# Row maxima of an attention kernel: folded into the transposed queries by VectorE, in a new order of all parts

### What is the reference?

```python
s = jnp.einsum('bhqd,bhkd->bhqk', q, k) / np.float32(np.sqrt(PA))
mask = jnp.tril(jnp.ones((L, L), bool))
s = jnp.where(mask[None, None], s, jnp.asarray(-jnp.inf, s.dtype))
att = jax.nn.softmax(s, axis=-1)
y = jnp.einsum('bhqk,bhkd->bhqd', att, v)
```

### Which lines change?

The negated maxima are no longer added by products. The spare rows 24 to 31 of each key strip become 1.0 in place of 0.0, and `mh` writes its high and low parts at columns 24 to 31 in place of 0 to 7, so that the transpose puts them on the spare rows. A new part `qm` (four for each sequence, one for each query head of a group) reads the transposed maxima from PSUM, multiplies them by a column of 0/1 per partition and adds the result to the transposed queries in place. The 32 pick products of each sequence and the copy `mtc` are gone; `e` is one product for each strip, and waits for `qm`. The bank of `mt` is held until the last `qm`.
The lists of all engines and of the banks are new. At the start, the first input is loaded ahead of the constants, the two exponentials of the decay are a part of their own (`pxx`), `dec` is cut into six, and ScalarE splits the first weights and takes the sums of squares ahead of the 16 decay exponentials.

```diff
-                g.memset(Ks[:, :, :, 24:32], 0.0)
+                g.memset(Ks[:, :, :, 24:32], 1.0)
...
-        def mtc(i, _):
-            act.wait_ge(S["mt"], at("mt", i))
-            if i >= 1:
-                act.wait_ge(S["e"], at("e", i - 1))
-            a.activation(MT[:], bank("mt", i)[:, 0:L], ACT.Copy).then_inc(S["mtc"], 1)
...
-                v.tensor_copy(Mh[:, :, :, 0:8:2].bitcast(F32R), mneg[:]).then_inc(S["mh"], 1)
+                v.tensor_copy(Mh[:, :, :, 24:32:2].bitcast(F32R), mneg[:]).then_inc(S["mh"], 1)
...
-                v.tensor_tensor(Mh[:, :, :, 1:8:2], mneg[:], Mh[:, :, :, 0:8:2], ALU.subtract).then_inc(S["mh"], 1)
+                v.tensor_tensor(Mh[:, :, :, 25:32:2], mneg[:], Mh[:, :, :, 24:32:2], ALU.subtract).then_inc(S["mh"], 1)
+
+        def qm(i, k):
+
+            dve.wait_ge(S["mt"], at("mt", i))
+            v.scalar_tensor_tensor(QT[:, k, :], bank("mt", i)[:, 0:L], pick[:, k:k + 1], QT[:, k, :].bitcast(F32), ALU.mult,
+                                   ALU.add).then_inc(S["qm"], 1)
...
-            pe.wait_ge(S["mtc"], at("mtc", i))
+            pe.wait_ge(S["qm"], at("qm", i, (1, 3, 3)[c]))
...
-                    mm(o3, KT[strip[j], 0:P], QT[strip[j], 2 * c:2 * c + 2, :], True)
+                    last = mm(o3, KT[strip[j], 0:P], QT[strip[j], 2 * c:2 * c + 2, :], True)
                 else:
-                    mm(o3, KT[strip[j], P:L], QT[strip[j], :, P:L], True)
-            for u in range(2 if c < 2 else G):
-                for j in range(HKV):
-                    g = 2 * c + u if c < 2 else u
-                    n = L if c < 2 else P
-                    last = mm(o[j][:, u * n:(u + 1) * n], PICK(strip[j], g), MT[strip[j], L - n:], False)
+                    last = mm(o3, KT[strip[j], P:L], QT[strip[j], :, P:L], True)
...
-    tens["c_pick"] = _np.stack([(_np.arange(P) % 32) // 2 == g for g in range(G)], axis=1)
+    tens["c_pick"] = _np.stack([(_np.arange(P) % 32 - 24) // 2 == g for g in range(G)], axis=1)
```

The beginning of ScalarE's list, before and after:

```diff
-        "pex pex pex pex pex pex pex pex phi phi phi ss1 xnhi va ss1 bcx bcx bcx bcx bcx bcx ga val xp bcx bcx xnhi va fhi "
+        "pxx phi phi ss1 phi pex pex pex pex pex pex pex pex xnhi va ga bcx bcx bcx ss1 bcx bcx val fhi bcx xp fhi fhi fhi "
```

More of the change, by code:

```diff
@@ L32 @@
     yt=1, t4=1, o=1, t5=1, upb=2, downb=1, t6=1, w1=2, w2=2, h1=2, h2=2, w3=1,
-    ss1=1, xnhi=1, va=1, ga=1, val=1, xp=1, bcx=8, ss2=1, t2c=1, relu=2, ss3=1, t3c=1, qk=1, vv=1, qtc=2, ktc=1, mtc=1,
+    ss1=1, xnhi=1, va=1, ga=1, val=1, xp=1, bcx=8, ss2=1, t2c=1, relu=2, ss3=1, t3c=1, qk=1, vv=1, qtc=2, ktc=1,
     ex=12, yv=1, t4c=1, ss4=1, t5c=1, relub=2, t6hi=1, sl=2, ghi=2, ge1=2, hhi=2, ge2=2,
-    st0=1, ag0=1, xh=1, xm=1, nrm=1, xnlo=1, conv=4, m=8, yg=1, xm2=1, xa=1, e2=1, nw=14, rp=3, qs=2, mx=12, mh=2, yn=2,
+    st0=1, ag0=1, xh=1, xm=1, nrm=1, xnlo=1, conv=4, m=8, yg=1, xm2=1, xa=1, e2=1, nw=14, rp=3, qs=2, mx=12, mh=2, qm=4, yn=2,
     xa2=1, xa3=1, st1=1, ag1=1, ln1=1, st2=1, ag2=1, ln2=1, t6lo=1, gt=2, st3=1, ag3=1, ln3=1,
@@ L42 @@
     t2=(1, "t2c"), up=(1, "relu"), down=(1, "xa"), t3=(1, "t3c"), qkv=(1, "rp"), qt=(1, "qtc"), kt=(1, "ktc"), s=(4, "mx"),
-    mt=(1, "mtc"), e=(4, "ex"), pv=(1, "yv"), yt=(1, "yn"), t4=(1, "t4c"), o=(1, "xa2"), t5=(1, "t5c"), upb=(1, "relub"),
+    mt=(1, "qm"), e=(4, "ex"), pv=(1, "yv"), yt=(1, "yn"), t4=(1, "t4c"), o=(1, "xa2"), t5=(1, "t5c"), upb=(1, "relub"),
     downb=(1, "xa3"), t6=(1, "t6lo"), w1=(1, "sl"), w2=(1, "gt"), h1=(1, "ge1"), h2=(1, "ge2"), w3=(1, "ln3"))
@@ L49 @@
     PE=(
[26 rows of a table removed]
[26 rows of a table added]
     ),
     Activation=(
-        "pex pex pex pex pex pex pex pex phi phi phi ss1 xnhi va ss1 bcx bcx bcx bcx bcx bcx ga val xp bcx bcx xnhi va fhi "
-        "bcx fhi bcx fhi bcx fhi fhi bcx ss2 fhi fhi t2c val fhi ga fhi xp fhi bcx bcx bcx bcx relu relu ss3 ss1 t3c ss2 qk "
-        "vv t2c relu relu xnhi va bcx ss3 bcx bcx t3c qtc ktc qtc bcx val xp bcx qk ga bcx bcx bcx ss1 mtc ex ex ex ex xnhi "
[9 rows of a table removed]
-        "ghi ghi xnhi relub ge1 hhi qtc ktc qtc ge1 hhi va bcx ss2 ge2 val t2c ge2 relu relu mtc ss1 ex ex ex ex bcx bcx xp "
[8 rows of a table removed]
@@ L99 @@
-        "hhi ktc qtc qtc ge1 ss4 hhi t5c xnhi relub ge2 ss2 ge2 t2c mtc ss1 va ex relu ex relu ex ex bcx bcx relub bcx val ga "
[8 rows of a table removed]
+        "pxx phi phi ss1 phi pex pex pex pex pex pex pex pex xnhi va ga bcx bcx bcx ss1 bcx bcx val fhi bcx xp fhi fhi fhi "
+        "fhi bcx fhi fhi bcx fhi fhi xnhi fhi va bcx ga bcx bcx val bcx bcx xp t2c ss2 bcx bcx bcx relu relu ss1 ss3 t3c qk "
+        "xnhi vv ss2 va t2c bcx bcx bcx val ga bcx xp bcx bcx ss1 relu relu ktc qtc ss3 bcx bcx qtc t3c qk xnhi va bcx bcx ga "
[9 rows of a table added]
@@ L108 @@
+        "bcx ghi ghi val yv relu xp bcx ge1 t4c ktc qtc hhi ge1 ss4 hhi t5c qtc relu relub ge2 ge2 relub bcx bcx bcx ex ex ex "
[8 rows of a table added]
+        "ga xp ge2 ss2 ge2 t2c bcx ss1 bcx bcx bcx bcx ktc qtc qtc ss4 relu relu t5c xnhi relub va relub ga bcx bcx val ss2 "
[7 rows of a table added]
     ),
     DVE=(
-        "st0 dec m01 ag0 st0 ag0 xh xm xh plm plm plm plm plm plm plm plm plo plo plo nrm fold fold xnlo fold xm st0 ag0 conv "
[32 rows of a table removed]
+        "st0 dec ag0 st0 ag0 xh m01 dec xh dec plo dec xm dec plo dec nrm plo plm plm plm plm plm plm plm plm xnlo fold fold "
[34 rows of a table added]
@@ L143 @@
     ),
     Pool=(
-        "zero r1 r1 r1 r1 r2 xr r2 r1 r1 r2 r2 fsc fsc fsc gp fsc fsc fsc fsc fsc fsc fsc flo flo flo flo flo flo flo sq flo "
-        "zero flo flo sq r3 xr r3 xr gp xr r4 r1 r4 r2 xr r3 r2 r3 xr sq sq r1 xr r4 r4 r1 r1 r2 r2 sel sel sel sel gp r1 sel "
-        "sel sel sel r3 xr r3 xr xr sel sel sel sel sq sq r2 r1 r2 r5 r5 sqb sqb r6 r6 x1 r7 r7 r4 r4 sel sel sel sel gp r1 "
-        "r1 xr xr r3 xr r3 sel glo sel sel glo sel r2 r2 sq sq sel sel sel sel hlo hlo r8 r8 r5 r5 outp sqb sqb r6 r6 sel sel "
@@ L149 @@
-        "x1 sel sel r7 r7 r4 r4 sel sel sel sel gp r1 r1 xr xr r3 xr r3 sel glo glo sel sel sel sq sq r2 r2 hlo hlo r5 r5 r8 "
-        "r8 sqb outp sqb r6 r6 sel x1 sel sel r7 sel r7 r4 r4 sel sel sel sel r1 r1 glo glo gp sel sel sel sel xr xr r3 xr r3 "
-        "hlo r2 r2 sq hlo sq r5 r5 r8 r8 sqb outp sqb sel sel sel sel r6 r6 x1 sel sel r7 sel r7 r4 sel r4 sel sel sel sel "
-        "glo glo gp xr xr r3 xr hlo r3 r1 r1 hlo sq sq r2 r5 r2 r5 r8 r8 sel sel sel sel outp sqb sel sel sel sel sqb sel sel "
@@ L153 @@
-        "sel r6 sel r6 x1 r7 r7 r4 r4 r5 r5 glo glo sqb r1 r1 hlo gp hlo xr xr r3 xr r3 sq sq r2 r8 r2 r8 sel sel sel sel "
-        "outp sqb sel sel sel sel r6 r6 x1 sel r7 sel r7 r4 sel r4 sel glo glo hlo hlo r5 r5 gp xr xr r3 xr r8 r3 r8 sq sq "
-        "outp r2 sqb r2 sel sel sel sel sqb r1 r1 sel sel r6 sel r6 sel x1 r7 r7 r4 r4 sel sel sel sel glo glo hlo hlo r5 r5 "
-        "r1 r1 gp xr xr r3 xr r3 r8 sq r8 sq outp r2 r2 sel sel sel sel sqb sqb sel sel sel sel r6 r6 x1 sel sel r7 r4 r7 r4 "
@@ L157 @@
-        "sel sel glo glo r5 r5 r1 r1 hlo gp hlo xr xr r3 xr r3 sq sq r2 r8 r2 r8 sel sel sel sel outp sqb sel sel sel sel sqb "
-        "sel sel sel r6 sel r6 x1 r7 r7 r4 r4 glo glo r5 r5 hlo gp hlo sqb xr r3 xr r3 xr r1 r1 r2 sq sq r2 r8 r8 sel sel sel "
-        "sel outp sqb sel sel r6 sel r6 sel x1 r7 r7 r4 r4 sel sel sel sel glo glo hlo r5 r5 hlo sqb gp r1 r1 xr xr r3 xr r3 "
-        "r2 r2 r8 r8 sq sq sel sel sel sel outp sqb sel sel sel r6 sel r6 x1 sel r7 sel r7 r4 sel r4 sel glo glo hlo hlo r5 "
@@ L161 @@
-        "r5 gp xr xr r3 xr r3 r2 r8 r2 r8 sq sq outp sel sel sel sel sqb sqb sel sel sel sel r6 r6 x1 sel sel r7 sel r7 r4 "
-        "sel r4 glo glo hlo r5 r5 hlo gp xr xr xr r3 r3 r8 r8 sel sq sq sel sel sel outp sqb sqb sel sel sel sel r6 r6 x1 sel "
-        "sel r7 sel r7 r4 sel r4 glo glo r5 r5 hlo gp hlo sqb xr xr r3 r3 sq r8 r8 sq outp sqb sel sel sel sel r6 r6 sel sel "
-        "x1 sel sel r7 r4 r7 r4 sel sel sel sel glo glo hlo hlo r5 r5 sqb r8 r8 sqb outp sel sel sel sel r6 r6 sel x1 sel sel "
@@ L165 @@
-        "r7 sel r7 sel sel sel sel glo glo hlo r5 r5 hlo sqb sqb r6 r6 x1 r7 r7 r8 r8 outp glo glo hlo hlo r8 r8 outp"
-    ),
-    SP=(
-        "loadx loadx loady loady loadx loadx loadx store loady loadx store loady loadx store loady loadx store loady loadx "
-        "store loady loadx store loady loadx store loady loadx store loady loadx store loady loadx store loady store loady "
-        "store loady store loady store loady store store"
+        "zero r1 r1 r1 r1 r2 r2 xr r2 r2 fsc fsc fsc fsc fsc fsc fsc fsc fsc fsc flo flo gp flo flo flo flo flo xr flo xr xr "
@@ new lines @@
+        "flo flo zero sq sq r3 r1 r3 r1 r1 r1 r2 r2 r4 gp r4 xr r3 xr xr r3 r2 r2 sq sq r1 r1 r4 r4 gp xr r3 xr xr r3 sq sq "
+        "r1 r1 sel sel sel sel r2 r2 sel sel sel sel sel sel sel sel r1 r1 gp xr xr r3 r3 r5 r5 sqb sqb r2 r2 r6 r6 x1 xr r7 "
```

(119 more changed lines are left out.)

### What does the profiler show before the change?

The page is one execution under the profiler, slowest core; times in us unless marked ns, Lnnn a source line. Parts: engine busy times, 40 slices in busy tenths (PEclk is TensorE's granted clock), DMA queues, the critical chain, the costliest instruction groups (busy, mean ns, idle before and its releaser), DMA issues. The chain is left out here.

```text
span 1010.8 us, 25899 instructions
## 1 busy us (share of the span) xinstructions
PE 915.9 (91%) x9760; PEld 787.6 (78%) x9760; DVE 639.5 (63%) x1740; ACT 585.5 (58%) x1235; POOL 464.8 (46%) x708
## 2 busy tenths in 40 slices
PE   0786999999999999999999999999999999978776
PEld 0675777878888788888888788888988888858575
DVE  6675979377676775847768574867667665645220
ACT  4352575838476766564765756566666767454432
POOL 3277153536364454452644445453635434453332
PEclk9998999999999999999999999999999999989788
DMA  8100000000000000000000000000000000000000
GB/s 281 45 17 7 5 4 6 3 17 2 12 7 12 7 7 8 6 12 2 18 7 12 2 6 12 7 12 7 12 2 12 2 2 12 1 12 2 11 6 6
DMA packets 17930, 15.78 MB, mean 16 GB/s; under 512 B 2064, under 2 KB 15760, under 8 KB 17552
## 3 DMA queue, kind: packets, MB, share of 16 engines
q1 hardware_dynamic: 17808, 14.12, 4.5%
HBM read 12.02 MB, written 2.10 MB: 14 GB/s over the span
## 5 line engine op out<-in xcount | busy, mean ns | idle before, releaser
L1164 PE MATMUL pool<-gH,w_h_hi 128*128 128x256 f32 x512 | 151.2, 295 | 5.7 <-POOL gL L546 2.2
L1164 PE MATMUL pool<-gL,w_h_hi 128*128 128x256 f32 x512 | 146.0, 285 | 0.0
L1164 PE MATMUL pool<-gH,w_h_lo 128*128 128x256 f32 x512 | 145.9, 285 | 0.0
L1064 DVE TENSOR_REDUCE mneg<-pool 128x2 f32<-128x512 f32 (+1 forms) x192 | 120.9, 681 | 38.8 <-PE pool L1164 38.8
L961 DVE TENSOR_TENSOR M<-pool,LM 128x512 f32<-128x512 f32 x128 | 87.7, 685 | 83.1 <-PE pool L1164 82.6
L729 ACT ACTIVATE PT<-pool 128x512 f32<-128x512 f32 x192 | 100.5, 602 | 37.5 <-PE pool L1164 37.2
L1164 PE MATMUL pool<-BC 64*128 64x256 f32 (+1 forms) x1024 | 113.0, 347 | 5.3 <-DVE M L962 3.0
L495 POOL TENSOR_SCALAR_AFFINE_SELECT PT<-PT 128x256 f32<-128x256 f32 (+1 forms) x192 | 91.5, 493 | 46.4 <-ACT PT L729 42.6
L1164 PEld LDWEIGHTS pool<-BC 64*128 64x128 f32 x1024 | 87.9, 188 | 28.9 <-issue 15.0
L1164 PEld LDWEIGHTS pool<-gH,w_h_hi 128*128 128x128 f32 x512 | 99.2, 194 | 8.4 <-issue 2.5
L641 ACT ACTIVATE BC<-pool 128x512 f32<-128x512 f32 x128 | 75.9, 607 | 49.0 <-PE pool L1164 47.0
(11 more groups left out here) (238 smaller groups left out, 2454.2 us busy)
## 6 DMA issues: line engine op xcount, KB each, us to landing
X<-in_x SPq DMA_DIRECT2D x16, 128.0 KB, 2.1
x<-in_x SPq DMA_DIRECT2D x16, 128.0 KB, 2.6
out<-ob SPq DMA_DIRECT2D x16, 128.0 KB, 1.9
hid<-in_w_h SPq DMA_DIRECT2D x1, 1024.0 KB, 9.1
gAB<-in_w_h SPq DMA_DIRECT2D x1, 1024.0 KB, 9.7
PT<-in_w_B SPq DMA_DIRECT2D x1, 512.0 KB, 4.9
PT<-in_w_C SPq DMA_DIRECT2D x1, 512.0 KB, 7.0
Qs<-in_s SPq DMA_DIRECT2D x1, 512.0 KB, 5.6
```

The costliest lines, as they stand in the source:

```text
L1064: v.reduce_max(dst, o, axis=AX.X, negate=True).then_inc(S["mx"], 1)
L1164: return p.matmul(o, lhsT, rhs, start=start, stop=True, skip_group_check=True)
```

### How fast was the old version?

| | before |
|---|---|
| time, median of 3 | 1010.11 us (1007.96 to 1010.45) |
| profiled execution, its own time | 1012.54 us |
| its span | 1010.8 us |
| TensorE matmul busy | 915.9 us (91%), 9760 instructions |
| TensorE weight load busy | 787.6 us (78%) |
| VectorE busy | 639.5 us (63%) |
| ScalarE busy | 585.5 us (58%) |
| GpSimd busy | 464.8 us (46%) |
| mean granted TensorE clock | 0.975 |

### What happened to the run time?

Change in run time: -3.1%.

| | before | changed |
|---|---|---|
| time, median (4 runs each) | 1010.28 us | 978.13 us |
| lowest to highest | 1007.96 to 1012.90 | 976.42 to 981.69 |
| span of the profiled execution | 1010.8 us | 974.7 us |
| TensorE matmul busy | 915.9 us | 888.5 us |
| TensorE without a matmul under way | 94.9 us | 86.2 us |

The changed kernel takes 0.9687 of the time before, 95% interval 0.9668 to 0.9707: 32 us less. The forecast was 991 us with a range of 978 to 1004 us, so the time lies 0.13 us inside its lower end, 13 us under the likeliest value.

What follows compares the result with a forecast made beforehand. The prediction took TensorE to bound the kernel through its middle. From 1010 us it took 18 for the picks, added 3 for the passes and took 4 for the start: 991 us, range 978 to 1004 us.

Steps and rivals of the forecast that it cites:

- the direction: Whole kernel: faster by over 0.3%, chance 0.87; within 0.3%, 0.05; slower, 0.08.
- the forecast's term for the order: At the kernel's start: earlier first transpose, some 5 us, and a fuller TensorE up to 100 us; counted as 4 us saved.
- a thin stretch: TensorE up to 100 us, busy 16.55 of 25 us from 75 to 100: an order that fills it could give more.
- The row at full clock from 300 to 400 us: Middle: TensorE busy 98.03 of 100 us, VectorE 63.94, so work taken from TensorE comes off the end nearly one for one.
- The removed picks: TensorE's 512 pick products, 22.4 us busy (12.9 and 9.5), partly overlapped with the product behind: 18 us saved.
- The start: Sums of squares ahead of 16 decay exponentials (6.49 us) bring the first transpose some 5 us earlier; 4 us counted.
- the reason for the earlier transpose: At the start, exponentials take 6.49 us of ScalarE ahead of the first sums, for which GpSimd waits until 20.86.
- The added passes: On VectorE, 64 passes at 475 ns add 30 us, lifting it to about 670 us, still well under TensorE.
- a net charge of 3 us: Two to four passes between transposed maxima and second scores cost 3 us, mostly at the end, where fewer sequences fill gaps.
- The way to the other side: Four passes delay second scores some 1.5 us in 16 sequences: 24 us against 22 saved, near 1015 us; slower 0.08.

### Why the forecast had the direction and a near time, and where its sum was wrong

**The main cause is the new order, for which the sum had only 4 us at the start.** Of the 32 us gained (1010.28 to 978.13 us), 22 come from the order: with the old pick products kept, the kernel in the new order took 986.73 us, ratio 0.9783. In the traces of the two orders with the same products, TensorE is without a matmul for 82.1 us in place of 94.9, and works 23.4 us in place of 45.2 at the half clock level of 1.2 GHz. These give 12.8 and (45.2 - 23.4) / 2 = 10.9 us. They arise in all stages: up to 100 us, in the middle and in the last 110 us the order saves 5.5, 2.1 and 5.2 us of waits and, by the same halving, 1.6, 5.6 and 3.6 us of clock. The step that failed is the forecast's term for the order. It held 4 us, for the start alone, and put the rest of the kernel and the clock at nothing, though it named a thin stretch (16.55 of 25 us busy from 75 to 100 us) that an order could fill. The profile before showed where time was lost: a mean clock of 0.975, and of 94.9 us without a matmul 42.9 in the first 100 us and 28.6 behind 900 us. The row at full clock from 300 to 400 us, from which the middle was taken to be bound by TensorE alone, did not stand for the whole middle: half-speed stretches at 425, 599 and 889 us lay beside it, and the new order had none there. Which of the moved parts does it, the runs don't tell apart.

The order's worth depends on what it carries. By the ratios to the kernel before it gives 22 us with the picks, 26 us with neither picks nor passes (0.9912 to 0.9657), and 38 us with the passes (1.0064 to 0.9687). The new way of adding the maxima, put alone into the old order, made the kernel some 6 us slower (1015.67 us, ratio 1.0064), so all of the gain needs the order.

**The removed picks were over-sized.** The forecast took 18 us from the 22.4 us in which pick products were under way. Measured, leaving them out of the old order gave 9 us (999.84 us, ratio 0.9912). In the new order, leaving out picks and ScalarE's copy of the maxima gave 13 us (from 986.73 to 976.51 us, ratios 0.9783 and 0.9657). The busy time of overlapping products is not what the engine gets back; the distance from the start of a group to the start of the next work comes nearer. TensorE's timeline for one group of second scores, first with picks (new order), then in the changed kernel:

```profile
429.91 0.51 PE L1172 MATMUL pool<-QT,KT 32*128 32x512 f32 x4
430.25 0.40 PE L1172 MATMUL pool<-MT,pick 32*128 32x256 f32 x8
430.58 1.27 PE L1172 MATMUL pool<-w_apj,hid 128*128 128x128 f32 x9
```

```profile
541.39 0.50 PE L1170 MATMUL pool<-QT,KT 32*128 32x512 f32 x4
541.82 0.64 PE L1170 MATMUL pool<-M,xpad 128*32 128x256 f32 x8
```

With picks the next work starts 0.67 us after the group began, without them 0.43 us: 0.24 us less. The trace before had the same 0.67 us (607.02 to 607.69 us). Every third group has 16 narrower picks in place of 8, and takes longer (new order with picks):

```profile
497.88 0.51 PE L1172 MATMUL pool<-QT,KT 32*128 32x512 f32 x4
498.21 0.57 PE L1172 MATMUL pool<-MT,pick 32*128 32x128 f32 x16
498.71 0.86 PE L1172 MATMUL pool<-M,xpad 128*32 128x256 f32 x16
```

Here the distance is 0.83 us, 0.40 more than without picks. So 32 x 0.24 + 16 x 0.40 = 14 us for the 48 groups, an estimate from these starts: close to the 13 us of the new order, and more than the 9 us of the old one, where TensorE's time without a matmul rose from 94.9 to 97.9 us. The Trainium skill, in Perfetto Trace Analysis under Identifying the Most-Contended Engine, calls matmul busy time a poor measure of how near TensorE is to its limit, because the products are pipelined. These runs agree: 22.4 us of busy time gave back 9 or 13 us.

**The start brought nothing.** The forecast gave 4 us for the first transpose coming earlier. It came 4.6 us earlier (21.65 against 26.29 us), but the first projection began at 29.72 us against 29.39 before, because the decay exponentials (6.49 us) had only moved, to between the sums of squares and the copy ahead of the projection, which they now hold up. With the old start put back into the changed kernel it took 977.42 us against 978.13. The forecast looked at the first product and not at the next one that depends on the moved work. It also gave only part of the reason for the earlier transpose: GpSimd's first operation on the sums began 2.25 us earlier (18.61 against 20.86 us), and took 0.20 us in place of 3.44.

**The added passes were sized well, but only for the new order.** The forecast had 475 ns for each of 64 passes and a net charge of 3 us. They took 476 ns, and in the new order the kernel took 976.51 us without them, ratio 0.9657 against 0.9687: about 3 us, not clear of nothing, as the intervals overlap. In the old order the same passes cost 15 us: with picks and copy replaced by them it took 1015.67 us, ratio 1.0064, against 999.84 us, ratio 0.9912, with the picks left out and no passes.

**The way to the other side had the time of another kernel, and not the mechanism.** The forecast put it at 1015 us, in the new order, by second scores held back some 1.5 us behind the passes in each of 16 sequences; its own terms, 24 us against 22 saved, give 1012. The old order with the passes in fact took 1015.67 us, but TensorE waited only 4.1 us for the new queries directly. With the result of the passes put aside, so that no score read it, the kernel still took 1016.11 us. What rose with the passes is TensorE's time without a matmul, by 9.1 us (97.9 to 107.0), and its time at the half level, the mean clock falling from 0.977 to 0.969. How the passes do that is not shown. VectorE's later parts may come later by the time of the passes. The bank of the transposed maxima is also held until the last pass, and ScalarE's copy of the next queries waits for the passes; both were still so with the result put aside. Why the new order is spared, whether by its five sequences mostly under way where the old list mostly has four, or by where it puts the passes, was not tried.

**The direction was right for half a reason.** The sum of 18 + 4 - 3 = 19 us saved stands against 32 measured, made of about 22 for the order, 13 for the picks in it and 3 back for the passes. Two errors, on the picks and on the start, were covered by a larger one with the other sign. That the time fell into the range at all, 0.13 us from its end, is luck.

### What carries over to other kernels?

When a change also reorders everything, price the order by itself: count the bounding engine's idle time, and half of its busy time at the lower clock level, in each stage of the trace before, since both can be had without one product fewer. They are a ceiling and not a forecast: here 94.9 and 22.6 us, of which the new order got 12.8 and 10.9. Price removed matmuls that run side by side by the distance between starts (0.67 or 0.83 us to 0.43 us here), not by their busy time. A pass added to an engine that is 63% busy is not free by that number: here the same 64 passes cost about 3 us in a list laid out with them and 15 us in one that was not.

### What did the runs show of the hardware that was not expected?

- The clock is a large part of what an order is worth. The kernel before ran TensorE for 45.2 us at the half level, the old way in the new order for 23.4, the changed kernel at a mean granted clock of 0.988 against 0.975. In the old order with the passes the mean fell to 0.969. It differs between executions of one kernel too: those of the kernel before ran from 0.972 to 0.982, and their spans from 1012.7 us, at 0.974, to 1004.2 us, at 0.982. In the kernel before, the longest of these stretches, from 940.70 to 950.94 us, began near the end of a wait of 3.40 us for GpSimd, in which TensorE had no matmul. The Trainium skill, in TensorE: Matmul & The Clock Gate under What's actually happening, says that the array runs at 1.2 GHz after idle time and at 2.4 GHz when busy; the trace agrees at this place. In the middle it took less: the half level from 425.29 us began behind two waits of 0.81 and 0.78 us for VectorE's maxima, with products between them, and lasted 3.41 us in which TensorE was busy for 3.37.

```profile
941.29 1.93 PE L1164 MATMUL pool<-PT,Va 128*32 128x256 f32 x16 [3.40 <-POOL PT L495]
...
940.70:950.94 10.24, 8.34 (x58) 6.46 (x59) 1.09 (x4) 4.82 (x8) 3.65 (x7) 0.50 0.01 2
```

- A GpSimd operation on two elements per partition took 3.44 us at the start of the kernel before (20.86 to 24.30 us), beside VectorE's passes with two operands in SBUF (21.28 to 24.25 us); the same operation took 0.20 us in the changed kernel (18.61 to 18.81 us), between two of them (15.94 to 16.63 and from 18.97 us). In the four other runs that start with the exponentials ahead of the sums it took 2.95 to 3.96 us, and in all five it ended 0.05 us behind the last of those passes. The Trainium skill, in SBUF — State Buffer under SBUF: two separate sides, says that such a VectorE operation and a GpSimd one can't hold the pair of ports that they share at the same time, and the loser waits; the durations and the ends fit that, and no run took it apart.

```profile
23.02 1.23 DVE L864 TENSOR_TENSOR w_C_lo<-PT,w_C_hi 128x1024 fp32r<-128x1024 f32 x1
24.26 0.72 POOL L464 TENSOR_TENSOR xr<-xh,rows 128x256 f32<-128x256 f32 x1
```
